# Fusing the two softmax exps of a head pair into one instruction, with one shared bound per pair

### Which function is being tuned?

```python
q = apply_rope(q) * scale
k = apply_rope(k)
dots = jnp.einsum('bnih,bnjh->bnij', q, k)
mask = i[:, None] < i[None, :]
dots = jnp.where(mask, jnp.float32(-100000.0), dots)
attn = jax.nn.softmax(dots, axis=-1)
o = jnp.einsum('bnij,bnjh->bnih', attn, v)
return o @ Wo.T + bo
```

### What does the change do?

The two score banks of a step become the halves of one PSUM tensor of 1024 columns, and the two exp tiles the halves of one SBUF tile. One exp reads and writes both. On diagonal steps it runs from the first used column to 1024, so it also covers the columns of the second head that nothing uses. One instruction has one bias, so both heads of a pair now share one bound: the squared norms are summed over all 128 partitions by a column of ones (before: by two columns, one per head), and one matmul in place of two spreads the bound. One small constant load goes.

```diff
@@ -165,10 +164,8 @@
     scl = sb("scl_sb", (128, 1), F32)
     ws0 = sb("ws0", (128, 5 * DM), BF16)
     ws1 = sb("ws1", (128, 5 * DM), BF16)
-    ptA0 = sb("ptA0", (128, 512), BF16)
-    ptA1 = sb("ptA1", (128, 512), BF16)
-    ptB0 = sb("ptB0", (128, 512), BF16)
-    ptB1 = sb("ptB1", (128, 512), BF16)
+    pt0 = sb("pt0", (128, 1024), BF16)
+    pt1 = sb("pt1", (128, 1024), BF16)
     t1b = sb("t1b", (128, 512), F32)
     t2b = sb("t2b", (128, 512), F32)
     vtmp = sb("vtmp", (128, 512), BF16)
...
@@ -195,18 +192,22 @@
     wbf1 = sb("wbf1", (128, 8), BF16)
     wbfp = [wbf, wbf1]
     wT = sb("wT", (8, NT * 128), BF16)
-    qmax = sb("qmax", (2, GRP), F32)
-    kmax = sb("kmax", (2, GRP), F32)
-    kmw = sb("kmw", (2, 1), F32)
-    mh2 = sb("mh2", (2, GRP), F32)
-    mh2b = sb("mh2b", (2, GRP), BF16)
-    shab = sb("shab", (2, 256), BF16)
-    negmh = sb("negmh", (128, 2 * GRP), F32)
-
-    qsqbK = ptA0
-    qsqbQ = ptA1
-
-    P = [ps("P%d" % i) for i in range(8)]
+    qmax = sb("qmax", (1, GRP), F32)
+    kmax = sb("kmax", (1, GRP), F32)
+    kmw = sb("kmw", (1, 1), F32)
+    mh2 = sb("mh2", (1, GRP), F32)
+    mh2b = sb("mh2b", (1, GRP), BF16)
+    negmh = sb("negmh", (128, GRP), F32)
+
+    qsqbK = pt0[:, 0:512]
+    qsqbQ = pt0[:, 512:1024]
+
+    S2 = [es.enter_context(nc.psum_tensor("S2_%d" % i, [128, 1024], F32))
+          for i in range(2)]
+    P = [ps("P0"), ps("P1"),
+         S2[0][:, 0:512], S2[0][:, 512:1024],
+         S2[1][:, 0:512], S2[1][:, 512:1024],
+         ps("P6"), ps("P7")]
 
     sem_names = ["st", "sv", "ss", "sld", "swp0", "swp1", "sxe0", "sxe1",
                  "sxf", "ssh0", "ssh1", "sst", "sxa0", "sxa1", "ssum", "srs"]
...
@@ -243,8 +243,7 @@
     wslot = [ws0, ws1]
     wpsem = ["swp0", "swp1"]
     xesem = ["sxe0", "sxe1"]
-    ptA = [ptA0, ptA1]
-    ptB = [ptB0, ptB1]
+    pt = [pt0, pt1]
     obt = [obt0, obt1]
     shsem = ["ssh0", "ssh1"]
     xn_tok = [xn_tok0, xn_tok1]
...
@@ -395,16 +394,16 @@
                     em.wait_val("t", "ss", sqv_p)
                     em.wait_val("t", "sv", rel.get(("kstatread",), 0))
                     stqv = em.op("t", lambda t:
-                                 t.matmul(P[7][0:2, 0:512], e2[:, :], qsqbQ[:, :],
+                                 t.matmul(P[7][0:1, 0:512], ones_r[:, 0:1], qsqbQ[:, :],
                                           start=True, stop=True), inc="st")
                     rel[("stqv",)] = stqv
                     em.wait_val("v", "st", stqv)
                     if win_p == 0:
                         em.op("v", lambda v, j_p=j_p:
-                              v.reduce_max(qmax[:, j_p:j_p + 1], P[7][0:2, 0:512], axis=AX.X),
+                              v.reduce_max(qmax[:, j_p:j_p + 1], P[7][0:1, 0:512], axis=AX.X),
                               inc="sv")
                     else:
-                        em.op("v", lambda v: v.reduce_max(kmw[:, :], P[7][0:2, 0:512], axis=AX.X))
+                        em.op("v", lambda v: v.reduce_max(kmw[:, :], P[7][0:1, 0:512], axis=AX.X))
                         em.op("v", lambda v, j_p=j_p:
                               v.tensor_tensor(qmax[:, j_p:j_p + 1], qmax[:, j_p:j_p + 1],
                                               kmw[:, :], op=ALU.max), inc="sv")
...
@@ -520,18 +519,16 @@
             em.op("v", lambda v: v.tensor_scalar(mh2b[:, :], mh2[:, :], -1.0, None,
                                                  op0=ALU.mult), inc="sv")
             em.wait("t", "sv")
-            em.op("t", lambda t: t.matmul(P[7][:, 0:GRP], shab[:, 0:128], mh2b[:, 0:GRP],
-                                          start=True, stop=True))
-            em.op("t", lambda t: t.matmul(P[7][:, GRP:2 * GRP], shab[:, 128:256],
-                                          mh2b[:, 0:GRP], start=True, stop=True), inc="st")
+            em.op("t", lambda t: t.matmul(P[7][:, 0:GRP], ones_r[0:1, 0:128], mh2b[0:1, 0:GRP],
+                                          start=True, stop=True), inc="st")
             em.wait("v", "st")
-            em.op("v", lambda v: v.tensor_copy(negmh[:, :], P[7][:, 0:2 * GRP]), inc="sv")
+            em.op("v", lambda v: v.tensor_copy(negmh[:, :], P[7][:, 0:GRP]), inc="sv")
             nmv = em.val("sv")
 
             if phases < 4:
                 continue
-            SA = [P[2], P[3]]
-            SB = [P[4], P[5]]
+            SA = [S2[0][:, 0:512], S2[1][:, 0:512]]
+            SB = [S2[0][:, 512:1024], S2[1][:, 512:1024]]
             em.wait("t", "ss")
             for j, dc in enumerate(dcs):
                 em.wait_val("t", "ss", rel[("vhev", s, dc)])
...
@@ -563,11 +560,8 @@
                                           inc="st" if base == 64 else None)
                             em.wait("s", "st")
                             em.op("s", lambda sc, kb=kb, off=off, j=j:
-                                  sc.activation(ptA[kb][:, off:512], SA[kb][:, off:512], AF.Exp,
-                                                bias=negmh[:, j:j + 1]))
-                            em.op("s", lambda sc, kb=kb, off=off, j=j:
-                                  sc.activation(ptB[kb][:, off:512], SB[kb][:, off:512], AF.Exp,
-                                                bias=negmh[:, GRP + j:GRP + j + 1]), inc="ss")
+                                  sc.activation(pt[kb][:, off:1024], S2[kb][:, off:1024],
+                                                AF.Exp, bias=negmh[:, j:j + 1]), inc="ss")
                             rel[("sexp", kb)] = em.val("ss")
                             rel[("expv", j, kc)] = em.val("ss")
                         if stage >= 1:
...
@@ -579,12 +573,12 @@
                                         last=(kc == nkc - 1):
                                   t.matmul(P[6][0:65, off:512],
                                            vhatg(j)[:, kc * 65: kc * 65 + 65],
-                                           ptA[kb][:, off:512], start=(kc == 0), stop=last))
+                                           pt[kb][:, off:512], start=(kc == 0), stop=last))
                             em.op("t", lambda t, kb=kb, kc=kc, off=off, j=j,
                                         last=(kc == nkc - 1):
                                   t.matmul(P[7][0:65, off:512],
                                            vhatg(j)[:, (16 + kc) * 65: (16 + kc) * 65 + 65],
-                                           ptB[kb][:, off:512], start=(kc == 0), stop=last),
+                                           pt[kb][:, 512 + off:1024], start=(kc == 0), stop=last),
                                   inc="st")
                     em.wait("s", "st")
                     em.wait_val("s", shsem[win % 2], 16 * rel.get(("shcnt", win % 2), 0))
```

More of the change, by code:

```diff
@@ L119, in build_program @@
     scl_d = din("scl", (128, 1))
-    shab_d = din("shab", (2, 256))
     out_d = nc.dram_tensor("out", [BC, L, DM], F32, kind="ExternalOutput").ap()
@@ L234, in const_loads @@
         g.dma_start(out=scl[:, :], in_=scl_d).then_inc(sems["sld"], 16)
-        g.dma_start(out=shab[:, :], in_=shab_d).then_inc(sems["sld"], 16)
     em.op("g", const_loads)
-    em.c["sld"] += 16 * 21
+    em.c["sld"] += 16 * 20
     N_CONST = em.val("sld")
@@ L469, in build_program @@
                     stkv = em.op("t", lambda t:
-                                 t.matmul(P[7][0:2, 0:512], e2[:, :], qsqbK[:, :],
+                                 t.matmul(P[7][0:1, 0:512], ones_r[:, 0:1], qsqbK[:, :],
                                           start=True, stop=True), inc="st")
@@ L475, in build_program @@
                         em.op("v", lambda v, j=j:
-                              v.reduce_max(kmax[:, j:j + 1], P[7][0:2, 0:512], axis=AX.X),
+                              v.reduce_max(kmax[:, j:j + 1], P[7][0:1, 0:512], axis=AX.X),
                               inc="sv")
                     else:
-                        em.op("v", lambda v: v.reduce_max(kmw[:, :], P[7][0:2, 0:512], axis=AX.X))
+                        em.op("v", lambda v: v.reduce_max(kmw[:, :], P[7][0:1, 0:512], axis=AX.X))
                         em.op("v", lambda v, j=j:
@@ L836, in _host_inputs @@
     ins["vini"] = vini
[L837 to L840, removed]
     return ins
```

### What does the profiler show before the change?

The page is one execution under the profiler, slowest core; times in us unless marked ns, Lnnn a source line. Parts: engine busy times, 40 slices in busy tenths (PEclk is TensorE's granted clock), DMA queues, the critical chain, the costliest instruction groups (busy, mean ns, idle before and its releaser), DMA issues.

```text
span 3395.0 us, 34607 instructions; the slowest of 8 cores (3378.5 to 3395.0 us)
## 1 busy us (share of the span) xinstructions
PE 2548.2 (75%) x11560; PEld 998.2 (29%) x11720; DVE 1088.5 (32%) x1902; ACT 1106.8 (33%) x2608; POOL 189.1 (6%) x365
## 2 busy tenths in 40 slices
PE   1169777897774499789931797779977745997999
PEld 1124222342221144244411342223422212442443
DVE  2357200372002244234433571004710032442443
ACT  3212688425874000000042126783267730000000
POOL 2000000000000100100000000000000001001000
PEclk9999787997877699899965897789977767998999
DMA  5031100010000311322230211000000003224222
GB/s 127 25 47 32 18 5 5 12 22 3 4 5 3 75 38 38 111 51 38 50 112 13 47 32 18 5 4 18 17 3 5 4 3 87 38 38 124 38 38 62
DMA packets 41820, 120.23 MB, mean 35 GB/s; under 512 B 8486, under 2 KB 8616, under 8 KB 36784
## 3 DMA queue, kind: packets, MB, share of 16 engines
q0 software_dynamic: 32432, 101.24, 14.2%
q1 hardware_dynamic: 9216, 16.78, 1.3%
HBM read 157.84 MB, written 16.78 MB: 51 GB/s over the span
## 4 chain that ended last, share of the span: by engine, by line
PE 61%; ACT 16%; DVE 10%; issue 6%; DMA 5%; POOL 2%; DVEq 1%; ACTq 0%; POOLq 0%; SPq 0%
PE P L694 30%; PE P L387 12%; ACT s_ptA L566 6%; PE P L554 5%; PE P L580 5%; ACT s_ptB L569 4%; PE P L585 3%; PE P L561 2%; DMA s_ws<-wex 2%; DMA s_UB<-x 2%; ACT s_onT L599 1%; DVE s_t1b L451 1%; DVE s_t2b L454 1%; DVE s_onT L658 1%; DVE s_t1b L456 1%
## 5 line engine op out<-in xcount | busy, mean ns | idle before, releaser
L694 PE MATMUL P<-s_ws,s_xnT 128*128 128x512 bf16 x4012 | 890.3, 382 | 108.8 <-DMA s_ws<-wex 104.4
L387 PE MATMUL P<-s_xnT,s_ws 128*128 128x512 bf16 x2496 | 575.9, 382 | 37.3 <-DMA s_ws<-wvn 28.6
L715 DVE SCALAR_TENSOR_TENSOR s_UB<-P,s_wcol,s_UB 128x512 f32<-128x512 f32 x512 | 384.4, 751 | 614.9 <-PE P L694 614.9
L694 PEld LDWEIGHTS P<-s_ws,s_xnT 128*128 128x128 bf16 x4096 | 403.0, 98 | 596.2 <-issue 121.3
L580 PE MATMUL P<-s_ptA,s_UB 128*65 128x512 bf16 (+3 forms) x640 | 272.0, 425 | 258.6 <-ACT s_ptB L569 253.2
L566 ACT ACTIVATE s_ptA<-P,s_negmh 128x512 bf16<-128x512 f32 (+3 forms) x640 | 397.5, 621 | 162.7 <-PE P L561 102.4
L569 ACT ACTIVATE s_ptB<-P,s_negmh 128x512 bf16<-128x512 f32 (+3 forms) x640 | 394.5, 616 | 0.0
L554 PE MATMUL P<-s_UB 64*128 64x512 bf16 (+3 forms) x1280 | 351.2, 425 | 2.0 <-DVE s_negmh L528 2.0
L387 PEld LDWEIGHTS P<-s_xnT,s_ws 128*128 128x128 bf16 x2560 | 241.8, 98 | 329.6 <-issue 57.3
L585 PE MATMUL P<-s_ptB,s_UB 128*65 128x512 bf16 (+3 forms) x640 | 274.4, 429 | 0.0
L420 DVE SCALAR_TENSOR_TENSOR s_t1b<-P,s_bkp,s_Ct 128x512 f32<-128x512 f32 x64 | 48.0, 751 | 587.7 <-PE P L387 582.8
(11 more groups left out here) (110 smaller groups left out, 1616.2 us busy)
## 6 DMA issues: line engine op xcount, KB each, us to landing
s_ws<-wex POOLq DMA_DIRECT2D x36, 1024.0 KB, 8.0
s_UB<-x POOLq DMA_DIRECT2D x32, 512.0 KB, 3.8
s_UB<-x POOLq DMA_DIRECT2D x64, 256.0 KB, 7.0
out<-s_UB SPq DMA_DIRECT2D x64, 256.0 KB, 2.0
s_ws<-wqp POOLq DMA_DIRECT2D x16, 256.0 KB, 5.1
s_ws<-wqs POOLq DMA_DIRECT2D x16, 256.0 KB, 6.0
s_ws<-wkp POOLq DMA_DIRECT2D x16, 256.0 KB, 6.9
s_ws<-wks POOLq DMA_DIRECT2D x16, 256.0 KB, 7.6
```

The lines of the kernel that those rows point to most:

```text
L387: t.matmul(psum[:, 0:512], sl[:, woff + fc * 128: woff + (fc + 1) * 128], xnT[:, fc * L + win * 512: fc * L + (win + 1) * 512], start=(fc ...
L694: t.matmul(bank[:, 0:512], src[:, fc * L + tt * 128: fc * L + (tt + 1) * 128], wslot[slot][:, fc * 512:(fc + 1) * 512], start=(fc == 0), s ...
L715: v.scalar_tensor_tensor(asl, bank[:, 0:512], wcol[:, tt * 8 + e: tt * 8 + e + 1], asl, op0=ALU.mult, op1=ALU.add), inc="sv")
```

### How fast was the old version?

| what | value |
|---|---|
| time, median of 2 runs | 3399.61 us |
| the profiled execution's own time | 3396.61 us |
| its span, slowest core (core 0) | 3395.0 us |
| spans of the 8 cores | 3378.5 to 3395.0 us |
| mean granted TensorE clock, core 0 | 0.863 |
| TensorE (PE) busy | 2548.2 us, 75% |
| ScalarE (ACT) busy | 1106.8 us, 33% |
| VectorE (DVE) busy | 1088.5 us, 32% |
| exps, first head (L566) | 640, 397.5 us busy, 621 ns mean |
| exps, second head (L569) | 640, 394.5 us busy, 616 ns mean |
| one attention stretch, 370 to 606 us | ACT busy 189.28 us, PE busy 176.11 us, clock 0.77 |

### What happened to the run time?

The edit saved 0.51% of the run time.

The change made the kernel 0.5% faster: the ratio of the times is 0.9949, 95% interval 0.9941 to 0.9958, or 17 us of 3399 (interval 14 to 20). The median is 3380.7 us.

The account below looks back on a forecast made before the run. Attention was taken as bound by a two-step loop through ScalarE and TensorE, not by either alone. 36 us saved against about 10 us for unused columns gave -26 us, 3374 us, between 3335 and 3400.

Parts of the forecast that it names:

- A loop over two steps: In attention at full clock, exp, V matmuls, scores and exp set two steps, 2.43 us; one exp shortens them by 0.16.
- 448 full-width steps: In attention, 384 steps below the diagonal and 64 full ones on it save 0.08 us each, 36 us.
- Unused columns: On diagonal steps, the exp covers unused second-head columns; +0.15 us on the path to each of 64 windows' outputs, about +10 us.
- The strongest way to the other side: At window ends, longer TensorE idle grows slow stretches by 4 steps in each of 64 windows: 84 us more, 3458 us.

### Why was the prediction right, and which term was too large?

**Main cause.** The measured gain, 0.5% (ratio 0.9949, interval 0.9941 to 0.9958), comes from one exp of 1024 columns in place of two of 512. With the exp split again and all the rest of the change kept, the ratio to the kernel before was 1.0003 (0.9976 to 1.0030), and the four attention stretches took 1032.3 us, against 1031.7 before and 1011.8 with the change. So no gain of the shared bound, the joined tensors or the dropped load can be seen. One exp of 1024 takes 1.11 us, where the pair took 1.27 from start to end, since the fixed part of 0.26 us, which the pair's overlap hid only in part, is paid once.

**A loop over two steps, not an engine.** The prediction said that at full clock (granted clock 1.00) a step is set by a loop of two steps through both engines (exp, V matmuls, scores of the step after next, exp), so that 0.16 us off the exp is 0.08 off a step. Right: two steps went from 2.43 to 2.27 us. A further cut of the exp by 0.21 us, with the matmuls unchanged, took two steps to 2.06 us. Had ScalarE alone been the limit, a step would have lost the whole 0.21 us.

**The term that was too large: 448 full-width steps (all 512 queries) at 0.08 us each, 36 us.** It priced all steps by the loop, at either clock. Measured, the intervals between exps that a full-width exp gates came down by 33 us, and not evenly:
- the 240 steps below the diagonal, from the third of a window on, were to give 19.2 us and gave 15.7. About 61 of them ran at half clock (granted 0.50), where the median step was 1.53 us before and after and the mean went only from 1.56 to 1.54: TensorE works without a pause there. The kernel with the exp cut to 0.90 us had the same 1.53. A rate of 0.08 us was booked where next to nothing could be gained, which makes about 3.5 us;
- the first two steps of a window were to give 9.0 us and gave 9.3, but in another way: the first interval fell by 0.14 us at either clock (median 1.14 to 1.00), since the scores of two steps are ready there and ScalarE runs its exps back to back, and at half clock, where most of the second intervals lie, these stayed (median 1.93 and 1.92);
- the last step before the diagonal and the first on it were to give 7.7 us and gave 1.9. But the interval from the second diagonal step to the third, for which nothing had been counted, gave 5.7: at full clock it went from 1.56 to 1.41 us, because the exp of the first diagonal step, which is of full width, ended 0.16 us sooner and let TensorE go on. That the two together give 7.6 us, as forecast, is in part luck: the saving was put on the wrong interval and halved.

**Unused columns: +10 us forecast, +12 measured.** The last exp of a window was to grow by 0.15 us on the way to the outputs. The interval from it to the next window grew from 3.24 to 3.41 us, 10.5 us in all, and the one before it by 1.4. With two exps kept on the last three steps of each window, 3.24 us came back and the kernel took 3367.7 us, ratio 0.9904 (0.9868 to 0.9940). With the last exp widened to all 1024 columns, 19.7 us more were lost at the same place and the kernel took 3402.2 us. So the unused columns took back nearly half of what the fusion could have given: 0.45% (0.9949 - 0.9904) of 0.96% (1 - 0.9904), or 14.2 of 34.1 us in the attention stretches of one execution each.

**The strongest way to the other side** was that the longer idle time of TensorE at the window's end would lengthen the half-clock stretches, up to 84 us. The direction is seen among the kernels with the fused full-width exp, the size is not. As the mean of 8 cores, half-clock time inside attention was 441 us with the short last exps, 470 with the change, and 496 with the widest last exps. The cores of one execution scatter widely (418 to 480, 437 to 485, 471 to 514 us), and the kernel before, with short last exps too, had 456 (436 to 466). The Trainium skill, "TensorE: Matmul & The Clock Gate", section "What's actually happening" in Part 1, says that activity releases the gate and idleness closes it; the order of the three numbers agrees, but a shorter full-width exp raised the time as well (last section). What it costs is small. With the short last exps, two cores had 474 and 480 us of half clock and took 1004 and 1005 us for the stretches; the other six had 418 to 439 and took 993 to 998. That is about 0.2 us for each us of half clock, and the other kernels' cores show the same (0.19 to 0.24). As an estimate from this, the 14 us more after the change (456 to 470) cost 3 us, and the 29 us between the changed kernel and the one with short last exps cost 6. At the window's end itself, where ScalarE evicts, half clock costs little: the interval is 3.59 us against 3.41.

**The sum.** -26 us were forecast. The traces show -20.7 us in the intervals, and the times -17 us, with an interval of -14 to -20. Of the 5.3 us between forecast and trace, 3.4 are the full-width steps, most of it their price at half clock, and 1.9 the unused columns. The time was inside the range of 3335 to 3400 us, which is wide against an effect of 17 us. The last 3 us between trace and times I can't assign: one profiled execution stands against a median of many, and the mean of 8 cores against the slowest.

### What carries over to other kernels?

Fusing two instructions saves the fixed cost that their overlap did not hide already (here 0.16 of 0.26 us), divided by the number of steps that the loop spans, and only at the clock at which the engine stands in that loop (here 0.08 us for a step in mid-window at full clock, 0.02 at half): price each clock level by itself. Where the joined instruction must cover columns that nothing uses, look for the place where no other work hides them (here the last step before the outputs are evicted), and leave the pair split there: with two exps kept on the last three steps of each window the gain was 0.96% (interval 0.6 to 1.3%) instead of 0.51%. One instruction has one bias, so the fusion also needs one bound for both heads: it is made from the sum of both heads' squared norms and so is never below either head's own. An instruction shortened in a loop can hand the limit to its unshortened neighbour, as here, where with the full-width exps cut to 0.90 us the V matmuls of the second diagonal step came to wait for its uncut exp (0.33 us).

### What was not expected?

- At half clock TensorE starts the two V matmuls 0.43 us apart (461.42 and 461.85) and then shows no idle time, and with the exp cut from 1.11 to 0.90 us the step stayed at 1.53 us: a faster ScalarE is worth nothing there. The Trainium skill, "TensorE: Matmul & The Clock Gate", section "Wait — 56ns, not 53.3ns?", gives 426.7 ns from start to start for 512 columns at the lower clock and 215.7 at the higher; the trace agrees at both, 0.43 and 0.21 us (486.51 and 486.72 before the change).
- A faster ScalarE lengthened the half-clock time too: with exps of 0.90 us the stretches had 497 us of it (475 to 527 by core), against 470 (437 to 485) with 1.11 us, though their last exps were the same. In each full-clock step TensorE still waits there, but why the clock was granted for less of the time stays open.
